# Two heads on one operand stack in the masked attentions, and an earlier copy of the value sums

**Trace summary.** One profiled execution on the slowest core, in us unless ns is written; L12 is line 12 of the kernel. 1 busy time (PEld: TensorE's weight loads), 2 busy tenths in 40 slices (PEclk: granted clock), 3 DMA queues, 4 the chain that ended last, 5 costly groups with the idle time before them and its releaser, 6 DMA issues. The chain is left out here.

```text
span 2209.0 us, 46965 instructions
## 1 busy us (share of the span) xinstructions
PE 1927.5 (87%) x14728; PEld 1590.4 (72%) x14728; DVE 1454.4 (66%) x3561; ACT 1187.3 (54%) x2600; POOL 630.1 (29%) x1131
## 2 busy tenths in 40 slices
PE   4999999999689999999988699899558885888868
PEld 3888899888568989888977577777445453755537
DVE  5676766766567667676766498798856542665635
ACT  2655655655355556555543387787423553255552
POOL 2443444543224444444432000000140115001131
PEclk7999999999799999999998699999867766977889
DMA  5000000000000000000000311110134211721210
GB/s 187 26 20 20 17 16 19 19 5 21 17 6 21 15 19 19 5 19 19 15 13 34 105 34 49 61 35 16 47 123 147 60 45 28 272 75 60 60 42 20
DMA packets 55729, 101.24 MB, mean 46 GB/s; under 512 B 7946, under 2 KB 31440, under 8 KB 54804
## 3 DMA queue, kind: packets, MB, share of 16 engines
q1 hardware_dynamic: 54564, 98.53, 13.9%
q10 hardware_dynamic: 1008, 0.70, 0.1%
HBM read 67.15 MB, written 26.54 MB: 42 GB/s over the span
## 5 line engine op out<-in xcount | busy, mean ns | idle before, releaser
L356 POOL TENSOR_TENSOR probs<-probs,denom 128x512 f32<-128x512 f32 x256 | 266.8, 1042 | 502.5 <-DVE denom L694 500.2
L683 DVE CUSTOM_DVE_ANT_0 junk<-bank,zeros,lk_pair 128x512 f32<-128x512 f32 x256 | 189.7, 746 | 42.5 <-PE bank L41 39.4
L1187 ACT ACTIVATE l1probs<-l1probs,l1neg_max 128x512 f32<-128x512 f32 x256 | 183.6, 721 | 49.5 <-DVE l1neg_max L1289 47.4
L571 ACT ACTIVATE probs<-bank,neg_max 128x512 f32<-128x512 f32 x256 | 176.2, 688 | 61.0 <-DVE neg_max L683 60.8
L1289 DVE CUSTOM_DVE_ANT_0 l1probs<-bank,l1mask 128x512 f32<-128x512 f32 x256 | 175.0, 686 | 31.8 <-PE bank L1083 27.5
L700 DVE TENSOR_TENSOR pt_lo<-bank,pt_hi 128x512 fp32r<-128x512 f32 x256 | 172.5, 674 | 6.5 <-ACT pt_hi L584 6.5
L584 ACT ACTIVATE pt_hi<-bank 128x512 fp32r<-128x512 f32 x256 | 152.4, 595 | 35.9 <-PE bank L466 35.9
L1094 PE MATMUL bank<-ident,l1probs 128*128 128x128 f32 x1024 | 161.4, 281 | 9.2 <-ACT l1probs L1187 6.0
L1917 DVE TENSOR_REDUCE l3neg_max<-bank 128x1 f32<-128x768 f32 x128 | 116.2, 950 | 69.9 <-PE bank L1693 69.7
L39 PE MATMUL bank<-pt_hi,v_hi 128*128 128x256 f32 x512 | 153.8, 300 | 8.0 <-DVE xs L670 5.7
L1094 PEld LDWEIGHTS bank<-ident,l1probs 128*128 128x128 f32 x1024 | 122.3, 143 | 41.5 <-issue 15.4
(11 more groups left out here) (402 smaller groups left out, 5780.8 us busy)
## 6 DMA issues: line engine op xcount, KB each, us to landing
raw<-in_packs_dram SPq DMA_DIRECT2D x17, 768.0 KB, 4.1
l3k_stack<-l_k_rows SPq DMA_DIRECT2D x32, 294.0 KB
l2k_stack<-l_k_rows SPq DMA_DIRECT2D x32, 196.0 KB
raw<-in_packs_dram SPq DMA_DIRECT2D x17, 277.0 KB, 2.7
wq_all<-in_wq_dram SPq DMA_DIRECT2D x2, 2048.0 KB, 8.6
l_k_rows<-l2k_hi SPq DMA_DIRECT2D x16, 256.0 KB, 3.1
l_k_rows<-l3k_hi SPq DMA_DIRECT2D x16, 256.0 KB, 2.9
l1q_stack<-l_q_rows SPq DMA_DIRECT2D x96, 32.0 KB
```

The source lines that it names most:

```text
L356: pool.tensor_tensor(probs[:, g % NPB, :], probs[:, g % NPB, :], denom[:, g % NPB:g % NPB + 1].broadcast_to([P, S]), ALU.mult)\
L571: act.activation(probs[:, g % NPB, :], s_bank(g), ACT.Exp, bias=neg_max[:, at], scale=SC0, accum_out=total[:, at]).then_inc(exp_ready, 1)
L683: dve.tensor_tensor_reduce(out=junk[:, g % 2, :], in0=s_bank(g), in1=zeros[:].broadcast_to([P, S]), scale=-SC0, scalar=lk_pair[:, b * QT + ...
L1187: act.activation(to, to, ACT.Exp, bias=at, scale=-1.0).then_inc(exp_ready, 1)
```

**Timings so far.**

| | before |
|---|---|
| median of three runs | 2193.4 us |
| profiled execution, time and span | 2210.85 us, 2209.0 us |
| mean granted TensorE clock | 0.908 |
| TensorE busy | 1927.5 us (87%) |
| VectorE busy | 1454.4 us (66%) |
| ScalarE busy | 1187.3 us (54%) |
| GpSimd busy | 630.1 us (29%) |

**Computes.**

```python
# l2: 512 keys from the audio tokens
a = layer_norm(audio_kv, gamma, beta)
Q, K, V = heads(hidden @ Wq.T), heads(a @ Wk.T), heads(a @ Wv.T)     # 16 heads of 16
scores = where(mask, Q @ K^T * 16**-0.5, -inf)
out = merge(softmax(scores) @ V) @ Wo.T
hidden = hidden + tanh(gate) * out

# l3: keys are 512 context tokens and the 256 latents themselves
h = concatenate([x, latents], axis=1)
q, (k, v) = heads(latents @ q_w + q_b), heads(h @ kv_w + kv_b)
attn = softmax(where(mask, q @ k^T / 16, -inf))
out = merge(attn @ v) @ out_w + out_b + latents      # then a norm and an MLP
```

**Modification.** The two halves of a tile move together: rows 0 to 47 carry one pair of heads, 48 to 95 the other, row 96 the mask, rows 97 and 98 the maxima. The key stack holds both heads, and the query stack has one slice for each of the four heads, with zeros in the rows of the other. The query stacks are blanked on VectorE at the start of each attention. The shift rows go in with two transfers for a group and not four. The value tile is packed with 17 columns for a head, and a 32-column slice reads into the next head. The copy of the value sums is issued at slot 2 and not 4. Several small tiles move into the scratch area.

```diff
@@ -1418,7 +1418,7 @@
 M2 = Masked("l2", 512, 0.25)
 M3 = Masked("l3", 768, 1.0 / 16)
 NH, HD, H8 = 16, 16, 8
-ROWS_S, ROWS_T = 49, 51
+ROWS_K, ROWS_S, ROWS_T = 49, 97, 99
 NG = 4 * B
 
 
@@ -1437,17 +1437,16 @@
         rows = sb("rows", [P, 2 * D])
         gate = sb("gate", [P, 1])
         x_t = [sb(f"x_t_{n}", [P, KD, T], FP32R) for n in ("hi", "lo")]
-        q_full = sb("q_full", [P, KD, Q])
         q_part = [sb(f"q_{n}", [P, KD, Q], FP32R) for n in ("hi", "lo")]
         k_part = [sb(f"k_{n}", [P, KD, SK], FP32R) for n in ("hi", "lo")]
-        q_stack = [sb(f"q_stack{i}", [P, 2, Q], FP32R) for i in range(4)]
+        q_stack = [sb(f"q_stack{i}", [P, 4, Q], FP32R) for i in range(4)]
         k_stack = [sb(f"k_stack{i}", [P, 2, SK], FP32R) for i in range(4)]
-        values = sb("values", [P, B, KT, NH, 32])
+        values = sb("values", [P, B, KT, NH * (HD + 1) + 15])
         pt = [sb(f"pt{i}", [P, 4, 2, Q]) for i in range(2)]
         scratch = w_raw[:].rearrange("p k w -> p (k w)")
-        late = sb("late", [P, 3 * D])
-        attn, av_sb = late[:, 0:QT * D].rearrange("p (t d) -> p t d", t=QT), late[:, QT * D:QT * D + Q]
-        mask_bias = late[0:B, 0:SK].rearrange("b (o k) -> b o k", o=1)
+        attn = scratch[:, 4 * D:6 * D].rearrange("p (t d) -> p t d", t=QT)
+        av_sb = scratch[:, 6 * D:6 * D + Q]
+        mask_bias = pt[1][0:B, :, :, :].rearrange("b h s q -> b (h s q)")[:, 0:SK].rearrange("b (o k) -> b o k", o=1)
         mask_words = S // 4 if mask_dram.dtype == UINT8 else S
         mask_raw = pt[0][0:B, :, :, :].rearrange("b h s q -> b (h s q)")[:, 0:mask_words].bitcast(mask_dram.dtype)
         neg_max = sb("neg_max", [P, 2, 8])
...
@@ -1544,18 +1542,17 @@
                     sp.wait_ge(st_done, (G - 3) * NS)
                 for half in range(2):
                     at = h8 + 2 * half
-                    sp.dma_start(k_stack[G % 4][half * 64:half * 64 + ROWS_S, :, :].bitcast(FP32),
-                                 k_rows[b, kk].rearrange("(r h) k -> r h k", h=H8)[:, at:at + 2, :]).then_inc(stack_loaded[G % 4], 16)
-                    sp.dma_start(q_stack[G % 4][half * 64:half * 64 + 3 * HD, :, :].bitcast(FP32),
+                    n = 3 * HD + half
+                    sp.dma_start(k_stack[G % 4][half * 3 * HD:half * 3 * HD + n, :, :].bitcast(FP32),
+                                 k_rows[b, kk].rearrange("(r h) k -> r h k", h=H8)[0:n, at:at + 2, :]).then_inc(stack_loaded[G % 4], 16)
+                    sp.dma_start(q_stack[G % 4][half * 3 * HD:(half + 1) * 3 * HD, 2 * half:2 * half + 2, :].bitcast(FP32),
                                  q_rows[b, kk].rearrange("(r h) q -> r h q", h=H8)[:, at:at + 2, :]).then_inc(stack_loaded[G % 4], 16)
 
             def load_shift(G):
                 sp.wait_ge(shift_ready, G + 1)
-                for half in range(2):
-                    for n in range(2):
-                        row = half * 64 + ROWS_S + n
-                        sp.dma_start(q_stack[G % 4][row:row + 1, :, :].bitcast(FP32),
-                                     shift[n][half * 4:half * 4 + 4, :].bitcast(FP32)).then_inc(shift_loaded, 16)
+                for n in range(2):
+                    sp.dma_start(q_stack[G % 4][ROWS_S + n:ROWS_S + n + 1, :, :].bitcast(FP32),
+                                 shift[n].bitcast(FP32)).then_inc(shift_loaded, 16)
 
             sp.dma_start(w_raw[:], weights.rearrange("(k p) w -> p k w", p=P)).then_inc(weights_loaded, 16)
             sp.dma_start(mask_raw, mask_dram).then_inc(mask_loaded, 16)
...
@@ -1588,14 +1585,11 @@
         @block.gpsimd
         def _(pool):
             def blank_values(b):
-                pool.memset(values[:, b], 0.0).then_inc(values_blank, 1)
-                pool.wait_ge(values_blank, 2 * b + 1)
-                pool.memset(values[:, b, :, :, HD:HD + 1], 1.0).then_inc(values_blank, 1)
+                pool.memset(values[:, b], 1.0).then_inc(values_blank, 1)
 
             pool.memset(mask_bias, 0.0).then_inc(mask_ready, 1)
             blank_values(0)
             for i in range(4):
-                pool.memset(q_stack[i][:].bitcast(FP32), 1.0).then_inc(setup_done, 1)
                 pool.memset(k_stack[i][:].bitcast(FP32), 1.0).then_inc(setup_done, 1)
             for b in range(1, B):
                 blank_values(b)
@@ -1613,13 +1607,11 @@
                 if 0 <= G - 1 < NG:
                     pool.wait_ge(shift_copied, G)
                     if G > 1:
-                        pool.wait_ge(shift_loaded, (G - 1) * 64)
+                        pool.wait_ge(shift_loaded, (G - 1) * 32)
                     pool.tensor_tensor(shift[1], shift_full, shift[0].bitcast(FP32), ALU.subtract).then_inc(shift_ready, 1)
                 if 0 <= G - 3 < NG:
                     done = G - 3
                     pool.wait_ge(inv_ready, done + 1)
-                    if done == 0:
-                        pool.wait_ge(mask_stored, 32)
                     if done % 4 == 0 and done:
                         pool.wait_ge(turn_done, done // 4)
                     at = done % 4 * 4 * HD
@@ -1681,17 +1673,15 @@
                     if n >= 2:
                         pe.wait_ge(max_done, n - 1)
                     for half in range(2):
-                        at = slice(half * 64, half * 64 + ROWS_S)
-                        pe.matmul(s_pair(n)[:, half, :], q_stack[G % 4][at, pair, qt * P:(qt + 1) * P],
-                                  k_stack[G % 4][at, pair, :], start=True, stop=True).then_inc(scores_done, 1)
+                        pe.matmul(s_pair(n)[:, half, :], q_stack[G % 4][0:ROWS_S, 2 * half + pair, qt * P:(qt + 1) * P],
+                                  k_stack[G % 4][0:ROWS_S, pair, :], start=True, stop=True).then_inc(scores_done, 1)
                 else:
                     for half in range(2):
-                        at = slice(half * 64, half * 64 + ROWS_S)
                         if n >= 1:
                             pe.wait_ge(max_done, 2 * n + half - 1)
                         for c in range(2):
-                            last = pe.matmul(sh.bank[half][:, c, 0:PW], q_stack[G % 4][at, pair, qt * P:(qt + 1) * P],
-                                             k_stack[G % 4][at, pair, c * PW:(c + 1) * PW], start=True, stop=True)
+                            last = pe.matmul(sh.bank[half][:, c, 0:PW], q_stack[G % 4][0:ROWS_S, 2 * half + pair, qt * P:(qt + 1) * P],
+                                             k_stack[G % 4][0:ROWS_S, pair, c * PW:(c + 1) * PW], start=True, stop=True)
                         last.then_inc(scores_done, 1)
 
             def shift_rows(G):
@@ -1704,15 +1694,13 @@
 
             def scores_turned(G, s):
                 u, h = s // 4, head_order[s % 4]
-                base, pair = pair_of(h)
                 if s == 0:
-                    pe.wait_ge(shift_loaded, (G + 1) * 64)
+                    pe.wait_ge(shift_loaded, (G + 1) * 32)
                 bank_free(pe, ("st", G, s))
-                rows_of = slice(base, base + ROWS_T)
                 for k in range(2):
                     at = slice((2 * u + k) * P, (2 * u + k + 1) * P)
-                    last = pe.matmul(t_bank(("st", G, s))[:, k * Q:(k + 1) * Q], k_stack[G % 4][rows_of, pair, at],
-                                     q_stack[G % 4][rows_of, pair, :], start=True, stop=True)
+                    last = pe.matmul(t_bank(("st", G, s))[:, k * Q:(k + 1) * Q], k_stack[G % 4][0:ROWS_T, h % 2, at],
+                                     q_stack[G % 4][0:ROWS_T, h, :], start=True, stop=True)
                 last.then_inc(st_done, 1)
 
             def av(G, i):
@@ -1720,7 +1708,8 @@
                 if i == 0 and G > 0:
                     pe.wait_ge(av_copied, G)
                 for h in range(4):
-                    last = pe.matmul(av_bank[h * 32:(h + 1) * 32, :], values[:, G // 4, i, G % 4 * 4 + h, :],
+                    at = (G % 4 * 4 + h) * (HD + 1)
+                    last = pe.matmul(av_bank[h * 32:(h + 1) * 32, :], values[:, G // 4, i, at:at + 32],
                                      pt[unit(G, i // 2) % 2][:, h, i % 2, :], start=i == 0, stop=i == KT - 1)
                 last.then_inc(av_done, 1)
 
...
@@ -1894,10 +1883,10 @@
                     dve.scalar_tensor_tensor(k_part[1][:, kk, at], bank[:, 0:width], cols[:, 2 + kk:3 + kk],
                                              k_part[0][:, kk, at].bitcast(FP32), ALU.add, ALU.subtract).then_inc(chunk_used, 1)
                 else:
-                    dve.wait_ge(values_blank, 2 * b + 2)
+                    dve.wait_ge(values_blank, b + 1)
                     t = 2 * L.chunks[n][2]
                     for i in range(2):
-                        last = dve.tensor_tensor(values[:, b, t + i, :, 0:HD],
+                        last = dve.tensor_tensor(values[:, b, t + i, 0:NH * (HD + 1)].rearrange("p (h d) -> p h d", h=NH)[:, :, 0:HD],
```

(24 more changed lines are left out.)

**Forecast.** The prediction took TensorE as the limit in both masked attentions, through its waits and its clock. It summed 2193 - 32 - 38 + 10 + 10 = 2143 us and predicted 2140 us, range 2085 to 2195.

**After the run.** The kernel now needs 2.3% less time.

The changed kernel takes 2145.7 us (median of ten runs, 2140.2 to 2151.3); the kernel before takes 2201.5 us over ten runs taken beside it. The ratio is 0.977 (95% interval 0.974 to 0.980): faster by 2.3%, or 56 us.

A forecast was written before the change was run, and what follows sets the result against it.

The forecast's parts named there:

- Step 1: Masked attentions: TensorE's wait for VectorE's copy of the value sums nearly all goes, 39 us, with 7 given back.
- Step 2: TensorE in both long stretches: fewer gaps keep the clock higher; half of 75 us is counted, 38 us.
- Step 3: Masked attentions: score products of one half no longer overlap transposed ones of the other; 10 us charged, an estimate.
- Step 4: Eight new memsets on VectorE at each attention's start cost at most some 10 us in all.
- The rival that was feared: Masked attentions: serial products add 2 us to each of 32 groups, clock stays, 2242 us; slower by over 1%: 0.11.

**Why the prediction was right, and what in it was not.**

The forecast was 2140 us with a range of 2085 to 2195; measured was 2145.7 us. The forecast gain was 53 us on a median of 2193.4 us over three runs, the measured one 56 us on 2201.5 us over ten. Direction and size are right, and so are the two mechanisms named, the wait and the clock. But inside the sum two terms were far off, in opposite directions, and cancelled: that the sum came out so close is luck.

**The main cause is the earlier copy of the value sums.** TensorE's transposes back of each group waited for it; made earlier, it takes that regular wait away, and TensorE's granted clock rises. With only that copy moved from the fifth slot to the third, and the stacks left short, the kernel takes 2145.6 us, a ratio of 0.973 (0.965 to 0.982) to the kernel before. The whole change takes 2145.7 us, a ratio of 0.977 (0.974 to 0.980). With everything of the change but the early copy it takes 2188.8 us, a ratio of 0.991 (0.987 to 0.995). The numbers below are from the profiled executions and from two stretches, one in each masked attention, from its first turned score product (the one that feeds Exp) to its last.

**Step 1, the wait before the transposes back disappears: right.** The prediction took 39 us for that wait and gave 7 back to other waits, 32 net. The wait was 17.4 and 21.8 us and is now 0.9 and 0.9. TensorE's idle time in the two stretches fell from 45 to 8 us, by 37. Nothing was given back in the whole change; with the early copy alone some 10 us were (idle time fell only to 19.5 us), most of it to the transfers of the shift rows in the third layer.

**Step 2, fewer gaps raise the clock: right in kind, too small.** The prediction counted 38 us, half of the 75 between busy time at the granted and at the full clock. The granted clock of the two stretches rose from 0.71 and 0.82 to 0.96 and 1.00. Busy time multiplied by the clock of its stretch is an estimate of the same work at full clock: 235 us before, 272 after. What is left of the busy time is what the low clock costs: 305 - 235 = 70 us before, 277 - 272 = 5 us after. The clock gave 65 us, by this estimate. With the early copy alone the clocks are 0.92 and 0.95 and the cost is 16 us, so the gaps suffice for 54 of the 65. The tall stacks with the late copy, where the gaps stay (40 us idle), have 0.89 and 0.95 and a cost of 22 us, so they would have given 48 on their own; the two overlap.

The Trainium skill, page "TensorE: Matmul & The Clock Gate", section "What's actually happening", says that the clock is set by how busy the array has been recently. The trace agrees as far as the gaps go. A run shows that busy time as the profile counts it is not the whole of it: with the tall stacks in place but only 49 and 51 of their rows read, TensorE was busy for 163.4 of 165.0 us in the third layer's stretch, and its mean clock was 0.66.

**Step 3, the loss of overlap between short products: undersized.** The prediction charged 10 us. In busy time multiplied by clock, the early copy alone has 247 us (109.06 x 0.92 + 153.87 x 0.95) and the whole change 272: the tall stacks cost some 26 us of TensorE work at full clock. At a clock of 1.00 the same ten products end 1.28 us after the first start with the short stacks and 1.69 us with the tall ones. The step that failed was to scale from one pair of products, read at a clock of 0.50 (1.2 GHz), where the saving is 0.15 us; the prediction did not count the pairs, and in the denser parts all ten products interleave. By the same estimate the loss goes mostly with the place and not with the number of rows: with 49 and 51 rows read out of the tall stack, all from partition 0, it is 263 us.

The Trainium skill, page "TensorE: Matmul & The Clock Gate", section "Part 3: Packing small matmuls — row/col tiling", says that a weight load runs under a product in flight only when the two use different row groups. The records do not bear out the "only": the ten tall products, which all start at partition 0, are recorded without a gap over 1.69 us, and their weight loads without a gap over 1.48 of these. The ends of products are modelled in these records, and no run here separates the weight loads from the products themselves. What the traces show is that the short products, which begin at partitions 0 and 64, interleave, and that the tall ones do not.

Steps 2 and 3 were forecast at -38 + 10 = -28 us. They measured about -65 + 37 = -28 us, with the change in busy time multiplied by clock from 235 to 272 as the 37. Some 26 of these are the stacks. The other 11 came with the early copy alone, and what they are stays open; part may be the way in which the mean clock is taken over idle moments. With the 37 us of idle time and 4 outside the stretches this gives the 70 us between the profiled executions; the medians are 56 us apart, so no term is known to better than some 10 us.

**Step 4, the memsets on VectorE cost up to 10 us: their cost is too small to be seen.** The prediction scaled from a copy of 256 columns in 0.41 us; for 1024 columns that is 1.6 us each, 26 us for the sixteen, and it did not say how 10 comes of it. There are sixteen of 0.91 us, 15 us of VectorE in all; the eight of the third layer start 1.18 us apart. At the start of the third layer VectorE had been idle 6.4 us for the high parts of the weights; from the end of the norm's last instruction to the first conversion of the queries it went from 16.6 to 17.8 us. Outside the two stretches the span even fell, from 1859.0 to 1854.7 us, though this remainder was 1859 and 1867 us in the two kernels without the memsets and 1854 to 1862 us in the four with them, so a cost of a few us would not show.

**The rival that was feared**, overlap lost, gaps only moved and the clock unchanged, at 2242 us, was true in its first part alone: the overlap was lost, at some 26 us and not the 64 feared, but the gaps did not move and the clock rose. The 15 us that its sum takes off again has no working.

**What the tall stack is worth.** On top of the early copy, nothing that can be measured: 2145.7 us against 2145.6, and 284.7 us in the two stretches against 282.4. It takes 12 us of idle time away (19.5 to 8 us; in the third layer the wait for the transfers of the shift rows fell from 11.0 to 2.5 us) and adds 14 us of busy time (263 to 277). The change also makes two of these transfers for a group where there were four, and no run separates that from the stacks. With the late copy the rest of the change is worth 17 us (2205.7 to 2188.8; 350.0 to 331.4 in the stretches), since there it holds the clock at 0.89 and 0.95 where the short stacks get 0.71 and 0.82. It makes the clock less sensitive to gaps, at a price in TensorE work; once the gaps are gone, gain and price are about equal.

**What the rows do to the clock.** With 49 and 51 rows read out of the tall stack, and all instructions, columns and waits kept, the kernel takes 2256.7 us and the clock of the stretches is 0.66 and 0.69, against 0.96 and 1.00 with 97 and 99 rows. With all rows read and the queries zero it takes 2140.1 us in one run, at 0.96 and 1.00. So the rows that are read set the clock here; zeros in the queries do not. The early copy alone also reads 49 and 51 rows in each score product, but from two places, partitions 0 and 64, with products of both recorded at the same time, and gets 0.92 and 0.95. That this simultaneous work is what keeps its clock up is argued, not shown.

**What to carry to other kernels.**

When TensorE runs at a low clock beside short, regular waits, look for the wait first and for its slot in the fixed order: one copy issued two slots too late cost 60 us (2205.7 against 2145.6), of which the wait's own idle time was less than 40. Two pairs of heads stacked into tall products, and short products at partitions 0 and 64, are rivals: here the first kept the clock up across gaps (0.89 and 0.95 against 0.71 and 0.82), the second overlapped (1.28 us against 1.69). Test the parts of a combined change one at a time, since here the cheap part carried the result alone.

**What the runs showed of the hardware.**

TensorE can be busy 99% of the time by the profile (163.4 of 165.0 us) and still get a mean clock of 0.66, when each score product reads 49 or 51 rows, all from partition 0. Reading 97 and 99 rows in the same instructions gives 0.96, with half of the head rows zero on the query side, and with all of them zero. Short products at partitions 0 and 64 interleave: ten of them take 1.28 us where ten tall ones with the same columns take 1.69 us.
